# Moving the second half of the gated values ahead on VectorE, and its square and block scales on ScalarE and GpSimd

## What was changed

On VectorE the first four operations of the second half (`q1`) go ahead of the finished row, whose sum moves behind them, and the last four go ahead of all of the next row's (`qx`). On ScalarE the square of the second half moves ahead of the exponential. On GpSimd the block scales of the second half move ahead of the table's product and sum on `hx`. Apart from that, the norm's bias takes one instruction where it took two, on GpSimd, in both norms.

```diff
-        PER = {ln1_v: 2, ln1_p: 4, ...
+        PER = {ln1_v: 2, ln1_p: 3, ...
-               o_t: 1, o_v: 4, o_p: 4, ...
+               o_t: 1, o_v: 4, o_p: 3, ...
...
         def norm_factors(eng, st, s, done):
             nc.gpsimd.tensor_scalar(st[:, 8:9], st[:, 7:8], EPS, None, ALU.add).then_inc(s, 1)
-            nc.gpsimd.tensor_scalar(st[:, 10:11], st[:, 6:7], -1.0, None, ALU.mult).then_inc(s, 1)
             eng.wait_ge(s, reg(eng, done(1)))
             nc.gpsimd.tensor_tensor(st[:, 9:10], st[:, 8:9], mhalf[:, :], ALU.pow).then_inc(s, 1)
-            eng.wait_ge(s, reg(eng, done(3)))
-            nc.gpsimd.tensor_tensor(st[:, 11:12], st[:, 9:10], st[:, 10:11], ALU.mult).then_inc(s, 1)
+            eng.wait_ge(s, reg(eng, done(2)))
+            nc.gpsimd.tensor_scalar(st[:, 11:12], st[:, 6:7], st[:, 9:10], -1.0, ALU.mult, ALU.mult).then_inc(s, 1)
...
                         norm_factors(pool, st2, o_p, lambda k: count(o_p, n, k))
-
+                    if runs(g):
+                        pool.wait_ge(hq_v, nth(pool, hq_v, g, 9))
+                        scale_parts(pool, NBH, 1, SQ, hq_p, lambda k: count(hq_p, g, 3 + k))
+                    if runs(n):
                         pool.wait_ge(o_s, nth(pool, o_s, n))
                         ...
                         nc.gpsimd.tensor_tensor(hx[:, :], hx[:, :], tab[:, 3, :], ALU.add).then_inc(aff_p, 1)
-                    if runs(g):
-                        pool.wait_ge(hq_v, nth(pool, hq_v, g, 9))
-                        scale_parts(pool, NBH, 1, SQ, hq_p, lambda k: count(hq_p, g, 3 + k))
...
                                              scale=st2[:, 9:10], bias=st2[:, 11:12]).then_inc(o_s, 1)
+                    if runs(g):
+                        square_half(g, 1)
                     p = later(g, 3)
                     if runs(p):
                         ...
                         nc.scalar.activation(ek[:, :, :], both(ps_k), ACT.Exp, scale=1.0 / (SX * SW)).then_inc(exp_s, 1)
                     if runs(q):
                         ln1_last(act, q)
-                    if runs(g):
-                        square_half(g, 1)
...
-                    if runs(o):
-                        dve.wait_ge(fin_v, nth(dve, fin_v, o, 1))
-                        nc.vector.tensor_tensor(x2[:, o[1] % 4, :], fin[:, :], x2[:, o[1] % 4, :], ALU.add).then_inc(fin_v, 1)
                     if runs(g):
                         gated(g, 3)
                         dve.wait_ge(h2_v, nth(dve, h2_v, g, 4))
                         for k in range(1, 5):
                             q1(k)
-                    if runs(n):
-                        dve.wait_ge(aff_p, nth(dve, aff_p, n))
-                        qx(1)
-                        qx(2)
+                    if runs(o):
+                        dve.wait_ge(fin_v, nth(dve, fin_v, o, 1))
+                        nc.vector.tensor_tensor(x2[:, o[1] % 4, :], fin[:, :], x2[:, o[1] % 4, :], ALU.add).then_inc(fin_v, 1)
                     if runs(g):
                         dve.wait_ge(hq_s, nth(dve, hq_s, g, 2))
                         for k in range(5, 9):
                             q1(k)
                     if runs(n):
-                        qx(3)
-                        qx(4)
+                        dve.wait_ge(aff_p, nth(dve, aff_p, n))
+                        for k in range(1, 5):
+                            qx(k)
```

More of the change, by code:

```diff
@@ L152, in rwkv_swiglu_kernel @@
         dn_t, fin_v = sem("dn_t"), sem("fin_v")
-        PER = {ln1_v: 2, ln1_p: 4, ln1_s: 1, ln1_t: 1, hT_s: 25, mix_v: 1, kinh_s: 3, kinl_p: 3,
+        PER = {ln1_v: 2, ln1_p: 3, ln1_s: 1, ln1_t: 1, hT_s: 25, mix_v: 1, kinh_s: 3, kinl_p: 3,
                kvr_t: 3, exp_s: 2, cin_p: 2, cout_p: 2, wkv_v: 12, rwh_s: 1, rwl_p: 1,
-               o_t: 1, o_v: 4, o_p: 4, o_s: 1, aff_p: 2, bias_p: 1, xq_v: 8, xq_s: 1, xq_p: 3, xt_in: 16,
+               o_t: 1, o_v: 4, o_p: 3, o_s: 1, aff_p: 2, bias_p: 1, xq_v: 8, xq_s: 1, xq_p: 3, xt_in: 16,
                gu_t: 4, sg_s: 4, h2_v: 4, hq_v: 16, hq_s: 2, hq_p: 6, ht_in[0]: 32, ht_in[1]: 32, dn_t: 1, fin_v: 2}
```

## What the kernel has to compute

```python
h = _layernorm(x) * (1 + ca) + sa
x = x + ga * rwkv(h)          # k, v, r products, a decaying scan over time, product with Wo
h = _layernorm(x) * (1 + cb) + sb
x = x + gb * ffn(h)

def fp4_quant_dequant(x):      # blocks of 16 along the last dim
    scale = jnp.maximum(jnp.max(jnp.abs(xb), axis=-1, keepdims=True) / 6.0, 1e-12)
    idx = jnp.searchsorted(_MID, jnp.abs(xb / scale))
    return _GRID[idx] * jnp.sign(xb) * scale

def ffn(x):                    # w_gate, w_up: 1408 x 512; w_down: 512 x 1408
    h = silu(fp4(x) @ fp4(w_gate).T) * (fp4(x) @ fp4(w_up).T)
    return fp4(h) @ fp4(w_down).T
```

## The kernel as it stood

| what | before |
|---|---|
| median of 3 runs | 2453.25 us (2453.02 to 2453.78) |
| profiled execution, its own time | 2449.58 us |
| span of its trace | 2447.4 us |
| PE busy | 2178.6 us (89%) |
| DVE busy | 2139.9 us (87%) |
| ACT busy | 1343.4 us (55%) |
| POOL busy | 1317.4 us (54%) |
| mean granted TensorE clock | 0.962 |

### Its profile

The page is one execution under the profiler, slowest core; times in us unless marked ns, Lnnn a source line. Parts: engine busy times, 40 slices in busy tenths (PEclk is TensorE's granted clock), DMA queues, the critical chain, the costliest instruction groups (busy, mean ns, idle before and its releaser), DMA issues.

```text
span 2447.4 us, 51506 instructions
## 1 busy us (share of the span) xinstructions
PE 2178.6 (89%) x14272; PEld 1400.7 (57%) x14272; DVE 2139.9 (87%) x3368; ACT 1343.4 (55%) x2792; POOL 1317.4 (54%) x1936
## 2 busy tenths in 40 slices
PE   4425999999999999999999999999999999999987
PEld 1314556665566656665566656665666656666653
DVE  7965999898989989898999989898989989899975
ACT  3455655555655655555555655565555655565421
POOL 6724555565455555665456545655556545655431
PEclk9657999999999999999999999999999999999999
DMA  5400222222222222222222222222222222221221
GB/s 168 161 9 35 49 53 59 68 53 50 59 59 63 57 50 59 63 57 51 59 56 61 61 53 59 63 57 51 59 57 60 61 53 59 63 58 45 50 46 41
DMA packets 302451, 146.84 MB, mean 60 GB/s; under 512 B 266929, under 2 KB 266929, under 8 KB 301113
## 3 DMA queue, kind: packets, MB, share of 16 engines
q1 hardware_dynamic: 295200, 143.01, 24.1%
q10 hardware_dynamic: 6944, 0.29, 0.2%
HBM read 63.47 MB, written 16.86 MB: 33 GB/s over the span
## 4 chain that ended last, share of the span: by engine, by line
DVE 26%; PE 19%; POOL 18%; issue 18%; ACT 6%; DMA 3%; DVEq 1%; POOLq 1%; SPq 1%; ACTq 0%
PE bank L1122 13%; POOL mixed L814 5%; PE bank L1210 4%; DVE nq L355 4%; DVE tq L353 4%; DVE mixed L1076 3%; POOL hx L858 3%; POOL hx L856 3%; DMA h2T<-h2l 3%; ACT hx L933 2%; ACT mixed L894 2%; POOL st L391 2%; DVE amax L345 2%; PE bank L1136 2%; DVE h2l L360 2%
## 5 line engine op out<-in xcount | busy, mean ns | idle before, releaser
L1122 PE MATMUL bank<-w_gu,xT 128*128 128x352 f16 x6144 | 939.2, 313 | 12.3 <-DMA xT<-hxl 11.7
L1122 PEld LDWEIGHTS bank<-w_gu,xT 128*128 128x128 f16 x6144 | 600.4, 98 | 349.6 <-issue 13.0
L1210 PE MATMUL bank<-w_dn,h2T 128*128 128x512 f16 x2112 | 496.5, 390 | 109.9 <-DMA h2T<-h2l 109.9
L1122 PE MATMUL bank<-mixed,w_pr 128*128 128x256 f16 x4608 | 515.8, 273 | 12.6 <-POOL mixed L814 12.4
L1122 PEld LDWEIGHTS bank<-mixed,w_pr 128*128 128x128 f16 x4608 | 451.8, 98 | 71.7 <-ACT mixed L894 12.8
L1210 PEld LDWEIGHTS bank<-w_dn,h2T 128*128 128x128 f16 x2112 | 205.8, 100 | 376.5 <-DMA h2T<-h2l 135.3
L901 ACT ACTIVATE sg<-bank 128x352 f32<-128x352 f32 x256 | 118.5, 463 | 447.7 <-PE bank L1122 447.4
L287 ACT ACTIVATE mixed<-bank,a_now 128x128 f32<-128x128 f32 x768 | 278.5, 555 | 0.0
L287 ACT ACTIVATE before<-bank,a_before 128x128 f32<-128x128 f32 x768 | 273.6, 477 | 1.4 <-PE bank L264 1.3
L871 POOL COPY carry<-num 128x2 f32<-128x2 f32 x64 | 19.0, 298 | 424.9 <-DVE den L1093 424.9
L814 POOL TENSOR_TENSOR mixed<-mixed 128x512 f16<-128x512 f32 x192 | 235.5, 1256 | 11.0 <-ACT mixed L894 11.0
(11 more groups left out here) (118 smaller groups left out, 3157.8 us busy)
## 6 DMA issues: line engine op xcount, KB each, us to landing
xa<-in_L_attn_x_dram SPq DMA_DIRECT2D x64, 256.0 KB, 2.7
x<-in_L_attn_x_dram SPq DMA_DIRECT2D x64, 256.0 KB, 2.7
out_dram<-x SPq DMA_DIRECT2D x64, 256.0 KB, 2.1
tab<-mod_dram SPq DMA_DIRECT2D x8, 1024.0 KB, 4.8
h2T<-h2l SPq DMA_TRANSPOSE x256, 2.7
x<-in_L_wmod_dram SPq DMA_DIRECT2D x3, 1024.0 KB, 5.1
mixed<-in_L_wmod_dram SPq DMA_DIRECT2D x3, 1024.0 KB, 6.2
mixed<-in_L_ffn_w_down_dram SPq DMA_DIRECT2D x4, 704.0 KB, 6.0
```

Of the source, the lines that this page charges most:

```text
L1122: last = nc.tensor.matmul(out, left[k][a], right[k][b], start=(k == 0 and i == 0), stop=(k == n - 1 and i == 2))
L1210: last = nc.tensor.matmul(ps_o[:, :], h2T[:, a, k, :], w_dn[:, b, k, :], start=(k == 0 and i == 0), stop=(k == IC - 1 and i == 2))
```

## Expected

VectorE and TensorE, both nearly full, were taken to stop each other in the tile loop. From a gain of 0.5 to 1.7 us per tile it took 1.0 us, 64 us in all, giving 2389 us, range 2355 to 2424 us.

## Measured

New time over old: 1.0191, so slower.

| what | before | after |
|---|---|---|
| median | 2453.52 us (2453.02 to 2455.87, 4 runs) | 2500.98 us (2499.01 to 2502.32, 4 runs) |
| span of the trace | 2447.4 us | 2496.8 us |
| DVE busy | 2139.9 us (87%) | 2258.2 us (90%) |
| POOL busy | 1317.4 us (54%) | 1214.1 us (49%) |
| PE busy | 2178.6 us (89%) | 2181.5 us (87%) |

The kernel became slower: ratio 1.0191, 95% interval 1.0173 to 1.0209, or 47.5 us in 64 tiles, 0.74 us per tile. VectorE runs the same 3368 instructions and is busy 118.3 us longer. That is the first thing to follow up: instructions were moved, and some of them became longer.

A forecast was written before the change was run, and what follows sets the result against it.

The forecast's parts named there:

- what VectorE needs for the rest of the second half, with the sum in it: VectorE in each tile, after the block maxima: about 5 us, so the row should just be there.
- reach its transposing DMA 0.6 to 2 us sooner: Second half ahead of the down product: reaches its transposing DMA between 0.6 us (shown step) and 2 us earlier.
- TensorE's wait for it: TensorE waiting for the transposed second half ahead of the down product: 109.9 us in all, 1.7 us per tile.
- 0.68 us for the sum: Finished row's sum on VectorE: its 0.68 us leaves the second half's path and fills the wait for the square.
- when the row would be ready: GpSimd: scales 1.80 us, then two row operations of 1.27 us, so ready about 4.4 us after the block maxima.
- VectorE's wait for the row: VectorE waiting for GpSimd's normalised row: 75.7 us, 1.2 us per tile, gone if ready when the second half is done.
- 64 us had been forecast for the order: Whole tile loop: 1.0 us gained per tile, 64 us in all.
- The norm's bias in one GpSimd instruction: Each norm: one small GpSimd instruction goes; no large work added or removed, and no gain of its own counted.
- gains of 32 to 110 us: Whole tile loop: between 0.5 us per tile (32 us) and 1.7 us per tile (110 us, TensorE's whole wait).
- The strongest rival: GpSimd's scales delay the row, VectorE's wait stays, the 0.68 us sum adds 44 us: 2497 us; slower had 0.08.

## Afterwards

### Why the prediction was wrong

The prediction was 2389 us (2355 to 2424), with 0.87 on faster; the kernel took 2500.98 us, ratio 1.0191.

**The main cause.** On VectorE, two operations per tile now meet GpSimd's two operations on the next row and stand still until these are done: the finished row's sum takes 1.60 us in place of 0.68, and operation 5 of the second half 1.95 us in place of 0.89. That is 1.97 us per tile. With all orders kept and only one input of each of these operations (and of operation 6) taken from PSUM in place of SBUF, the kernel took 2399.7 us, 101 us less; it does the same operations, on values that are not the reference's. So the collision is the whole loss and more.

**The step that failed.** The prediction put what VectorE needs for the rest of the second half, with the sum in it, at about 5 us; in the step shown from the trace after it took 7.1 us, from the end of the block maxima at 1360.46 us to 1367.54 us, and 1.97 us of that is standing still. So the second half did not reach its transposing DMA 0.6 to 2 us sooner, and TensorE's wait for it went from 109.9 to 117.1 us. The prediction took VectorE's durations from the rows before (0.68 us for the sum) and carried them to new places, while it moved GpSimd's operations of 1.27 us by 1.8 us at the same time. It worked out when GpSimd would be running, about 1.8 to 4.4 us after the block maxima, and used that only to ask when the row would be ready. It did not ask what VectorE would be executing in that stretch.
The trace of the kernel before already held the price. There another sum on a row (L1013, `x2 = tq + x2`, the same shape, two SBUF inputs) took 0.7 us in 41 of 58 steps and 1.29 to 1.65 us in 17, and in every step it met GpSimd's three subtractions of 128x512 (L814). In the 17 it began 2.28 us or more after the start of the first of these, which is while the third was running if the 3.39 us of the three are split evenly, and ended about 0.55 us after the third, not far from its own length. In the 41 it began 2.16 us or less after that start and kept its length, and the three subtractions took 3.84 us together in place of 3.39. One of the 17:

```profile
L1013 DVE TENSOR_TENSOR x<-tq,x 128x512 f32<-128x512 f32 x58 | 54.0, 931 | 0.0
```

```profile
1468.29 3.39 POOL L814 TENSOR_TENSOR mixed<-mixed 128x512 f16<-128x512 f32 x3
1470.84 1.39 DVE L1013 TENSOR_TENSOR x<-tq,x 128x512 f32<-128x512 f32 x1
```

Operation 5 of the second half met GpSimd before as well, but there GpSimd was the one that stood: the last of its three scale operations, issued at 1481.72 us, 0.10 us behind operation 5, took 0.92 us in place of the 0.27 us that it takes in the kernel after. It took 0.92 us 56 times in 58 steps.

```profile
1481.62 0.89 DVE L353 SCALAR_TENSOR_TENSOR tq<-sq,h 128x704 f32<-128x704 bf16 x1
```

At operation 5 the change moved the standing from GpSimd, busy for 54% of the span, to VectorE, busy for 87%.

The Trainium skill, SBUF — State Buffer, section "SBUF: two separate sides", says that VectorE and GpSimd have a port pair in common that is locked for a whole instruction, and that a VectorE instruction with two SBUF inputs contends for it with a GpSimd instruction that reads SBUF. The traces agree: operation 5 took 1.95 us beside GpSimd with two SBUF inputs and 0.88 us beside the same GpSimd operation with one.

**What held.** VectorE's wait for the row did go, from 75.7 us to 5.0 us, because the row is ready by the time that the second half is done. The prediction had the row ready about 4.4 us after the block maxima, and in the step shown it came 4.3 us after them, but by luck: the scales took 1.16 us in place of 1.80, and the two operations on the row 2.96 us, from the start of the first to the end of the second, in place of 2.54. The wait is worth 1.2 us per tile, and 1.97 us of standing still ate it: 0.8 us per tile, 50 us in 64 tiles, where 47.5 us were measured. Without the collisions the order and the shorter norm together gain 55 us, 2399.7 us against 2454.75 us for the kernel before on the same chip, where 64 us had been forecast for the order.

**What was left out.** The norm's bias in one GpSimd instruction was taken as nothing. Alone, on the kernel before, it gave 2432.7 us, 22 us less, and VectorE's wait for the row that GpSimd makes ready fell from 75.7 to 58.5 us. So of the 55 us without collisions the new order holds about 33 on top of the shorter norm, half of what was forecast for it; that 2399.7 us lies in the stated range is partly luck. The range itself is not what its terms give: gains of 32 to 110 us lead to 2421 and 2343 us, not to 2424 and 2355.

**The strongest rival had the right time for the wrong reason.** The way to slower that the prediction named gave 2497 us: GpSimd's scales hold the row up, VectorE's wait for it stays, and the sum's 0.68 us come on top. The wait in fact vanished, and the sum was not added work but longer work. A time that fits does not make a mechanism; the count of busy time did, 118 us more for the same 3368 VectorE instructions.

**Which move brings the collision.** With GpSimd's scales alone put back behind the row the kernel took 2455.5 us, so 45 us of the loss went when that move was undone. With the finished row's sum alone put back ahead of the last gated piece it took 2488.4 us: operation 5 was clear, but operation 6 was hit in its place (1.81 us for 0.89), and VectorE waited 0.84 us for the square.

### What to carry to other kernels

When an order on VectorE or GpSimd changes, list for each GpSimd operation that reads SBUF what VectorE will be executing beside it, and count the VectorE operations with two SBUF inputs at their length plus what is left of GpSimd's; a duration from a row holds only in the company that it was measured in. When busy time grows and the count of instructions does not, compare the mean ns of each group before any wait. An input that can lie in PSUM takes the operation out of the collision, as it did for the sum and operation 5 here.

### What the runs showed that was not expected

GpSimd is held too. With the finished row's sum put back alone ahead of the last gated piece, GpSimd's second operation on the row (L860) started 0.26 us into operation 5 and took 1.76 us in place of 1.27, and then operation 6, issued meanwhile, took 1.84 us in place of 0.89:

```profile
1531.93 0.89 DVE L353 SCALAR_TENSOR_TENSOR tq<-sq,h 128x704 f32<-128x704 bf16 x1 [0.86 <-ACT sq L365]
1532.19 1.76 POOL L860 TENSOR_TENSOR hx<-hx,tab 128x512 f32<-128x512 f32 x1
1532.86 1.84 DVE L355 SCALAR_TENSOR_TENSOR nq<-sq,tq 128x704 f16<-128x704 bf16 x1
```

Over the run the two took 1.72 and 1.81 us on average. In these steps the engines took turns in the order in which they asked, so moving one operation out of the way handed the collision to the next. And one GpSimd instruction on a single column, 0.29 us long on average, was worth 22 us in 64 tiles when it left each norm.
